# First graph layer as (A x) W instead of A (x W + b)

## The chip, the cores and the metric

The program runs on one core of one Trainium2 chip. The metric is device time in microseconds. The kernel before takes 430.83 us, the median of three runs (429.93 to 431.45).

## The reference

The input x is 64 batches of 128 nodes with 128 channels, all in float32. What matters here is the first layer, since the rest stays as it is:

```python
h = relu(einsum('ts,bsh->bth', adj, x @ Wg0 + bg0))      # first graph layer
h = relu(einsum('ts,bsh->bth', adj, h @ Wg1 + bg1))      # second graph layer
for p in 1..4:                                           # windows of p nodes
    last = lstm_last(Wih[p-1], Whh[p-1], ..., windows of h)
    h[:, last node of each window] = last
x = layernorm(x + h)
x = layernorm(x + second_network(x))                     # graph product, W1, W2, two batch norms
```

The product with `adj` runs over nodes, the one with `Wg0` over channels. They can be exchanged: adj (x Wg0 + bg0) = (adj x) Wg0 + (row sums of adj) times bg0.

## The kernel before, in words

The five engines have one instruction list each, written by hand, and meet in semaphores. An engine takes its list strictly in order, so a step that waits holds up all that stands behind it on its engine.

The graph stage fills the first 100 us. It has four rounds (`graph_round(r)` on TensorE, ScalarE and VectorE), each over 16 batches in four groups `q` of four batches. A group is one PSUM bank of 128 x 512. A round on TensorE is:

1. `xt_in` times `wg0`, 16 products of 128 columns in full float32 (`data_stationary`, line 399): the data is the stationary operand, the matrix moves. VectorE adds `bg0` on the way out (`add_bias`, line 874) and so fills `ynat`.
2. A step of the one-node LSTM (`one_step`, lines 389 to 393) of the previous round.
3. `ynat` times `adjT`, 16 products of the same kind; ScalarE takes the relu out of PSUM into `h1T` (line 646).
4. The next one-node step.
5. `h1T` times `wg1`, 16 products; VectorE adds `bg1` into `ynat` again.
6. `ynat` times `adjT` for three groups; ScalarE writes the relu, rounded, to `g_hi` (line 656), and VectorE the rest of it to `g_lo` (line 900).
7. The first one-node step of this round, the fourth group of 6, and the second step.

Full-precision products take two passes through the array each, as the trace shows them. The one-node steps work otherwise: an operand is split into a rounded part of type float32r and its rest, also float32r, and a gate is three single-pass products of 512 columns (rest of weight by rounded data, rounded by rounded, rounded by rest), with the weights stationary.

A one-node step `n` has three gates on ScalarE, then on VectorE `cell` (L880), a tanh on ScalarE (L638), and on VectorE the full result `hT` (L885), its rounded part (L890) and its rest (L894). VectorE's list interleaves these four with the steps of the round that are due: `in_turn(n, others)` issues one of `others` behind each of the four. In a round, `in_turn((r-1)*Q+1, xw)` takes the four adds of `bg0`, `in_turn((r-1)*Q+2, [])` none, and `in_turn((r-1)*Q+3, hw)` the four adds of `bg1`.

The first round has set-up besides. VectorE works out the degrees of the graph; the roots of the degrees (`degree_roots`) stand on VectorE behind the four adds of `bg0`, and TensorE needs them for one small transposition (line 434) ahead of the `wg1` products. GpSimd splits the LSTM weights (`lw_hi`, `lw_lo`; lines 362 and 364) in that time.

After the graph stage come the windows of 2 to 4 nodes, the first layer norm, and the second network.

Of the kernel before, what the change touches and what calls it, by code (L numbers as in the profile page):

```python
# [5 lines left out]
F32 = mybir.dt.float32  # L6
F32R = mybir.dt.float32r
# [4 lines left out]
P = 128  # L12
B = 64
T = 128
GB = 4
# [102 lines left out]
        self.eng.wait_ge(self.sem, self.base + self.n)  # L118


def build(nc, xT_d, xs_d, mats_d, lw_d, vecs_d, out_d):
    ctx = ExitStack()
    with ctx:
        base = nc.sbuf_base
        KB = 1024
        arena_bytes = 198 * KB
        ctx.enter_context(nc.sbuf_tensor("arena", [P, arena_bytes // 4], F32))
        start = base + (-base) % 32

        def at(name, off_kb, shape, dt=F32):  # L130

            size = 4
            for n in shape[1:]:
                size *= n
            assert off_kb * KB + size <= arena_bytes, name
            return nc.alloc_sbuf_tensor_at(name, shape, dt, offset=start + off_kb * KB)

        def sb(name, shape, dt=F32):
            return ctx.enter_context(nc.sbuf_tensor(name, shape, dt))
# [4 lines left out]
        xt_in = at("xt_in", 96, [P, Q, NT])  # L144
        ynat = at("ynat", 104, [P, Q, NT])
        h1T = at("h1T", 112, [P, Q, NT])
        g_hi = at("g_hi", 120, [P, Q, NT], F32R)
        g_lo = at("g_lo", 190, [P, Q, NT], F32R)
        lw_hi = at("lw_hi", 128, [P, 7, 512], F32R)
# [10 lines left out]
        hs_lo = at("hs_lo", 184, [P, 2, NT], F32R)  # L160
        centre = at("centre", 188, [P, P])

        x_res = at("x_res", 96, [P, 2, T, HB])
        x1 = at("x1", 0, [P, B, P])
        h1 = at("h1", 32, [P, HC, G * NT])
# [3 lines left out]

        mats = sb("mats", [P, NMAT * P + 2 * HC * P])  # L170
        vecs = sb("vecs", [P, V_END])
        wg0, bg0, adjT, adj, wg1, bg1 = (mats[:, k * P:(k + 1) * P] for k in range(NMAT))
        w1T = mats[:, NMAT * P:(NMAT + HC) * P].rearrange("p (h c) -> p h c", h=HC)
        w2T = mats[:, (NMAT + HC) * P:].rearrange("p (h c) -> p h c", h=HC)
        lbias = sb("lbias", [P, 4, 4])
        ident = sb("ident", [P, P])
        zeros = sb("zeros", [P, P])
        ahatT = sb("ahatT", [P, P])
        dsm = sb("dsm", [P, 8])
        lnst = sb("lnst", [P, 2, Q * GB, 6])  # L180
        lnsm = sb("lnsm", [P, 2, 8, Q * GB])
        st1 = sb("st1", [P, HC, G, 6])
        st2 = sb("st2", [P, G, 6])
        mv = sb("mv", [P, 3, 2])
# [135 lines left out]
        @block.sync  # L320
        def _(sp):
            sp.dma_start(mats[:, 0:P], mats_d[:, 0:P]).then_inc(first_in, 16)
            sp.dma_start(mats[:, P:NFIRST * P], mats_d[:, P:NFIRST * P]).then_inc(graph_in, 16)

            def load(r, q):
                sp.dma_start(xt_in[:, q, :].rearrange("p (b s) -> p b s", b=GB),
                             xT_d[:, batches(r * Q + q), :]).then_inc(x_in[q], 16)

            for q in range(1, Q):
                load(0, q)  # L330
            sp.dma_start(mats[:, NFIRST * P:], mats_d[:, NFIRST * P:]).then_inc(mats_in, 16)
            sp.dma_start(vecs[:, :], vecs_d).then_inc(vecs_in, 16)
            sp.dma_start(lw_raw[:, 0, :], lw_d[:, 0, :]).then_inc(lw_in[0], 16)
            sp.dma_start(lw_raw[:, 1:, :], lw_d[:, 1:, :]).then_inc(lw_in[1], 16)
            for r in range(1, ITERS):
                for q in range(Q):
                    sp.wait_ge(xw_done, (r - 1) * Q + q + 1)
                    load(r, q)

            sp.wait_ge(one.gate_done, 3 * G)  # L340
            for half in range(2):
                sp.dma_start(x_res[:, half, :, :], xs_d[:, half, :, :]).then_inc(xres_in[half], 16)

            for r in range(ITERS):
                for q in (3, 0, 1, 2) if r == 2 else (0, 1, 3, 2) if r == 3 else range(Q):
                    sp.wait_ge(*normalised(r, q))
                    own = batches(r * Q + q)
                    sp.dma_start(out_d[:, own, :], x1[:, own, :]).then_inc(out_saved, 16)
            sp.wait_ge(out_saved, 16 * G)

        @block.gpsimd
        def _(pool):

            nc.gpsimd.memset(ident[:, :], 0.0).then_inc(ident_step, 1)
            pool.wait_ge(ident_step, 1)
            nc.gpsimd.affine_select(out=ident[:, :], in_=ident[:, :], compare_op=ALU.not_equal, fill=1.0,
                                    base=0, pattern=[[-1, P]], channel_multiplier=1).then_inc(ident_step, 1)

            for k in range(7):
                if k < 2:  # L360
                    pool.wait_ge(lw_in[k], 16)
                nc.gpsimd.tensor_copy(lw_hi[:, k, :], lw_raw[:, k, :]).then_inc(lw_hi_ready, 1)
                pool.wait_ge(lw_hi_ready, k + 1)
                nc.gpsimd.tensor_tensor(lw_lo[:, k, :], lw_raw[:, k, :], lw_hi[:, k, :].bitcast(F32),
                                        ALU.subtract).then_inc(lw_ready, 1)

            pool.wait_ge(lw_ready, 7)
            nc.gpsimd.memset(centre[:, :], -1.0 / P).then_inc(centre_step, 1)
            pool.wait_ge(centre_step, 1)
            nc.gpsimd.affine_select(out=centre[:, :], in_=centre[:, :], compare_op=ALU.not_equal,  # L370
                                    fill=1.0 - 1.0 / P, base=0, pattern=[[-1, P]],
                                    channel_multiplier=1).then_inc(centre_step, 1)

            pool.wait_ge(bn_ready, 2)
            for n in range(6, G):
                nc.gpsimd.tensor_scalar(outT[:, grp(n)], outT[:, grp(n)], bnsm[:, 6, 2:3], bnsm[:, 7, 2:3],  # L376
                                        ALU.mult, ALU.add).then_inc(bn2_pool, 1)

        @block.tensor
        def _(pe):  # L380
# [31 lines left out]
            def graph_round(r):  # L412

                for q in range(Q):
                    if r or q:
                        pe.wait_ge(x_in[q], r * 16 + 16)
                    else:
                        pe.wait_ge(x_first, 16)
                    if r:
                        pe.wait_ge(g_lo_ready, (r - 1) * Q + q + 1)  # L420
                    data_stationary(q, xt_in, wg0, xw_done, None if r or q else x_in[0])
                if r:
                    one_step((r - 1) * Q + 2)
                else:
                    pe.wait_ge(graph_in, 16)
                for q in range(Q):
                    pe.wait_ge(xw_ready, r * Q + q + 1)
                    data_stationary(q, ynat, adjT, ag1_done)
                if r:
                    one_step((r - 1) * Q + 3)  # L430
                else:
# [182 lines left out]

        @block.scalar
        def _(act):
            act.dma_start(xt_in[:, 0, 0:P], xT_d[:, 0, :]).then_inc(x_first, 16)
            act.dma_start(xt_in[:, 0, P:].rearrange("p (b s) -> p b s", b=GB - 1), xT_d[:, 1:GB, :]).then_inc(x_in[0], 16)
            act.wait_ge(deg_ready, 1)
            nc.scalar.activation(dsm[:, 4:5], dsm[:, 3:4], ACT.Sqrt).then_inc(deg_root, 1)  # L620

# [16 lines left out]
                nc.scalar.activation(gg[:, n % 2, :], cell[:, n % 2, :], ACT.Tanh).then_inc(one.tanh_ready, 1)  # L638

            def graph_round(r):  # L640
                if r:
                    one_gates((r - 1) * Q + 2)
                    one_tanh((r - 1) * Q + 2)
                for q in range(Q):
                    act.wait_ge(ag1_done, r * Q + q + 1)
                    nc.scalar.activation(h1T[:, q, :], bank[q][:, :], ACT.Relu).then_inc(h1_ready, 1)
                if r:
                    one_gates((r - 1) * Q + 3)
                    one_tanh((r - 1) * Q + 3)
# [170 lines left out]
        def _(dve):  # L820
# [50 lines left out]
            def add_bias(n, b, done, ready):  # L871
# [3 lines left out]
                                bank[q][:, :].rearrange("p (k c) -> p k c", k=GB),  # L875
                                b[:, None, :].to_broadcast([P, GB, P]), ALU.add).then_inc(ready, 1)

            def one_cell(n):
                dve.wait_ge(one.gate_read, 3 * (n + 1))
                V.tensor_tensor(cell[:, n % 2, :], gi[:, n % 2, :], gg[:, n % 2, :],  # L880
                                ALU.mult).then_inc(one.cell_ready, 1)
# [29 lines left out]
                    other()  # L911

            def graph_round(r):
                xw = [lambda q=q: add_bias(r * Q + q, bg0, xw_done, xw_ready) for q in range(Q)]
                hw = [lambda q=q: add_bias(r * Q + q, bg1, hw_done, hw_ready) for q in range(Q)]
                if r == 0:
                    for other in xw:
                        other()
                    degree_roots(set_up)
                    scale_adjacency()  # L920
                    for other in hw:
                        other()
                else:
                    in_turn((r - 1) * Q + 1, xw)
                    in_turn((r - 1) * Q + 2, [])
                    in_turn((r - 1) * Q + 3, hw)
                for q in range(Q - 1):
                    relu_lo(r * Q + q)
                in_turn(r * Q, [lambda: relu_lo(r * Q + Q - 1)])
# [314 lines left out]
```

## Time and profile before

| | |
|---|---|
| runs | 430.83 us, median of 3 |
| the profiled execution | 430.48 us, span 428.7 us |
| TensorE busy | 412.4 us, 96% of the span |
| VectorE busy | 331.0 us, 77% |
| ScalarE busy | 294.2 us, 69% |
| GpSimd busy | 22.6 us, 5% |
| granted TensorE clock | 1.00 but in the last slice |
| rounds of the graph stage start at | 4.20, 24.06, 46.97, 69.73 us |

Times in rows are microseconds from the span's start. PE is TensorE, DVE VectorE, ACT ScalarE, POOL GpSimd. A row of the timeline gives the start, the length, the engine, the line of the program and what it writes from what; a count such as x32 says that equal neighbours are merged in it. In brackets stands the idle time ahead of it and what ended that. Instructions of one engine overlap by some tenths: their distance, not their length, is what a row of them takes.

### The profile page before, as it was taken

The page shows a single profiled execution, that of the slowest core. Times are in us where ns is not written, and L with a number is a line of the kernel's source. Part 1 is how long each engine was busy: PE and PEld are TensorE (multiplying, and loading weights), DVE is VectorE, ACT ScalarE, POOL GpSimd, SP SyncE. Part 2 cuts the span into 40 slices and gives each one's busy share as a digit, 9 for nine tenths or more (in the row PEclk, how much of TensorE's full clock was granted, in tenths as well). Part 3 has the DMA queues.
Part 4 walks back from the last instruction along what each step waited for, and adds up shares of the span by engine and source line. Part 5 has one row for each costly group of instructions (what it writes and reads, how often), then busy time and mean ns, then how long its engine had stood idle before and what let it go on. Part 6 is the DMA issues. An engine that isn't in the chain of part 4 may idle for free.

```text
span 428.7 us, 5730 instructions
## 1 busy us (share of the span) xinstructions
PE 412.4 (96%) x2082; PEld 328.9 (77%) x2082; DVE 331.0 (77%) x719; ACT 294.2 (69%) x534; POOL 22.6 (5%) x32
## 2 busy tenths in 40 slices
PE   9999999998999999999999999989999899899993
PEld 9999998986878888999998888868867555344762
DVE  5687768677787778778777788888699876688896
ACT  1466756686768767676767656666988988794376
POOL 2730000000000000000000000000000000000700
PEclk9999999999999999999999999999999999999998
DMA  8330300008100000000000000000000000000045
GB/s 296 136 99 1 99 2 0 2 0 341 52 0 2 1 1 2 0 2 0 0 2 0 2 1 0 2 1 0 2 0 2 2 0 2 0 0 0 2 167 224
DMA packets 5930, 15.44 MB, mean 36 GB/s; under 512 B 784, under 2 KB 1296, under 8 KB 5520
## 3 DMA queue, kind: packets, MB, share of 16 engines
q1 hardware_dynamic: 5616, 14.83, 9.3%
q8 instruction: 16, 0.26, 0.2%
q10 hardware_dynamic: 288, 0.26, 0.2%
q14 instruction: 10, 0.08, 0.1%
HBM read 10.90 MB, written 4.19 MB: 35 GB/s over the span
## 4 chain that ended last, share of the span: by engine, by line
PE 62%; DVE 23%; ACT 12%; issue 2%; DVEq 0%; ACTq 0%
PE bank L389 13%; PE bank L393 13%; PE bank L390 13%; PE bank L399 10%; PE bank L594 6%; PE bank L532 3%; ACT x L797 2%; DVE lnst L1150 2%; DVE x_res L986 2%; DVE hbuf L965 2%; ACT gg L684 1%; DVE cell L952 1%; DVE gi L950 1%; DVE st L1071 1%; PE bank L513 1%
## 5 line engine op out<-in xcount | busy, mean ns | idle before, releaser
L389 PE MATMUL bank<-h_hi,lw_lo 128*128 128x512 f32 (+1 forms) x182 | 70.9, 390 | 2.7 <-ACT x L688 1.6
L390 PE MATMUL bank<-h_hi,lw_hi 128*128 128x512 f32 (+1 forms) x182 | 70.8, 389 | 0.0
L393 PE MATMUL bank<-h_lo,lw_hi 128*128 128x512 f32 (+1 forms) x182 | 70.7, 388 | 0.0
L684 ACT ACTIVATE gg<-cell 128x512 f32<-128x512 f32 (+1 forms) x50 | 30.6, 613 | 53.5 <-DVE cell L952 39.8
L389 PE MATMUL bank<-hs_hi,lw_lo 128*128 128x512 f32 (+1 forms) x128 | 49.6, 388 | 1.1 <-DVE hs_hi L978 1.1
L623 ACT ACTIVATE gi<-bank,lbias 128x512 f32<-128x512 f32 (+1 forms) x66 | 44.0, 667 | 7.8 <-PE bank L393 6.3
L393 PE MATMUL bank<-hs_lo,lw_hi 128*128 128x512 f32 (+1 forms) x128 | 49.2, 385 | 0.0
L390 PE MATMUL bank<-hs_hi,lw_hi 128*128 128x512 f32 (+1 forms) x128 | 48.9, 382 | 0.0
L623 ACT ACTIVATE go<-bank,lbias 128x512 f32<-128x512 f32 (+1 forms) x66 | 44.6, 675 | 0.0
L623 ACT ACTIVATE gg<-bank,lbias 128x512 f32<-128x512 f32 (+1 forms) x66 | 44.3, 671 | 0.0
L389 PEld LDWEIGHTS bank<-h_hi,lw_lo 128*128 128x128 f32 x182 | 34.2, 188 | 10.5 <-ACT x L688 1.8
L393 PEld LDWEIGHTS bank<-h_lo,lw_hi 128*128 128x128 f32 x182 | 34.2, 188 | 6.9
L390 PEld LDWEIGHTS bank<-h_hi,lw_hi 128*128 128x128 f32 x182 | 34.2, 188 | 6.5
L965 DVE TENSOR_TENSOR hbuf<-go,gg 128x512 f32<-128x512 f32 (+1 forms) x36 | 24.0, 668 | 19.6 <-ACT gg L684 19.6
L399 PE MATMUL bank<-mats,ynat 128*128 128x128 f32 x256 | 30.5, 275 | 0.0
L399 PEld LDWEIGHTS bank<-mats,ynat 128*128 128x128 f32 x256 | 30.1, 192 | 0.6
L532 PE MATMUL bank<-aggT,mats 128*128 128x512 f32 x64 | 29.2, 597 | 0.5 <-ACT aggT L693 0.5
L594 PE MATMUL bank<-hr,mats 128*128 128x512 f32 x64 | 27.7, 594 | 1.5 <-ACT hr L774 1.5
L389 PEld LDWEIGHTS bank<-hs_hi,lw_lo 128*128 128x128 f32 x128 | 24.0, 188 | 6.0 <-DVE hs_hi L978 2.0
L393 PEld LDWEIGHTS bank<-hs_lo,lw_hi 128*128 128x128 f32 x128 | 24.0, 188 | 5.5 <-DVE hs_lo L980 1.2
L376 POOL TENSOR_SCALAR outT<-outT,bnsm 128x512 f32<-128x512 f32 x10 | 7.9, 805 | 373.8 <-DVE bnsm L1118 373.8
L623 ACT ACTIVATE gf<-bank,lbias 128x512 f32<-128x512 f32 (+1 forms) x32 | 21.1, 661 | 9.2 <-PE bank L393 8.5
(124 smaller groups left out, 772.0 us busy)
## 6 DMA issues: line engine op xcount, KB each, us to landing
x_res<-xs_dram SPq DMA_DIRECT2D x2, 2048.0 KB, 9.4
out_dram<-x SPq DMA_DIRECT2D x16, 256.0 KB, 2.0
xt_in<-xT_dram SPq DMA_DIRECT2D x15, 256.0 KB, 3.7
lw_raw<-lw_dram SPq DMA_DIRECT2D x1, 1536.0 KB, 8.4
mats<-mats_dram SPq DMA_DIRECT2D x1, 384.0 KB, 5.3
lw_raw<-lw_dram SPq DMA_DIRECT2D x1, 256.0 KB, 5.1
xt_in<-xT_dram ACTq DMA_DIRECT2D x1, 192.0 KB, 3.3
mats<-mats_dram SPq DMA_DIRECT2D x1, 192.0 KB, 3.0
```

The source lines that it names most:

```text
L389: nc.tensor.matmul(out, lw_lo[:, wk, cols], hi, start=start, stop=False)
L390: nc.tensor.matmul(out, lw_hi[:, wk, cols], hi, start=False, stop=False)
L393: return nc.tensor.matmul(out, lw_hi[:, wk, cols], lo, start=False, stop=stop)
L399: last = nc.tensor.matmul(bank[q][:, k * P:(k + 1) * P], data[:, q, k * P:(k + 1) * P], moving, start=True, stop=True)
L532: nc.tensor.matmul(w1_bank(r, q, h)[:, :], w1T[:, h, :], aggT[:, q, :], start=True, stop=True).then_inc(w1_done, 1)
L594: last = nc.tensor.matmul(bank[q][:, :], w2T[:, h, :], hr[:, q, h, :], start=h == 0, stop=h == HC - 1)
L623: nc.scalar.activation(out, src, ACT.Tanh if g == TANH_G else ACT.Sigmoid, bias=lbias[:, p - 1, g:g + 1]).then_inc(done, 1)
L684: nc.scalar.activation(gg[:, s, 0:n], cell[:, s, 0:n], ACT.Tanh).then_inc(w.tanh_ready, 1)
L797: last = nc.scalar.activation(x1[:, r * Q * GB + c, :], sum_bank(r, q)[:, k * P:(k + 1) * P], ACT.Copy, scale=lnsm[:, r % 2, 4, c:c + 1])
L965: V.tensor_tensor(h_places(s, k)[0], wb(go[:, s, :], p), wb(gg[:, s, :], p), ALU.mult).then_inc(w.h_full, 1)
L986: V.tensor_tensor(early(x_res, half, i), early(x_res, half, i), early(hT, half, i), ALU.add).then_inc(early_sum, 1)
L1150: ln2.then(V.bn_stats(lnst[:, r % 2, q * GB + k, :], sum_bank(r, q)[:, k * P:(k + 1) * P]))
```

## The change

The first layer becomes (A x) W. `xT`, with channels on the partitions, is replaced by `xn`, the same array with nodes on the partitions, so that the 16 full-precision products of step 1 take `adjT` as the moving operand and give A x with channels on the partitions. ScalarE copies that, rounded, to `ax_hi`, VectorE subtracts it from the bank into `ax_lo`, and step 3 becomes per group three single-pass products with `Wg0` stationary, split once by GpSimd into `w0_hi` and `w0_lo`. The bias is now per channel times the row sum of `adj`: one product of `bg0` and `adjT` in the first round, kept in SBUF as `rowbias` (in the place of the zeros for the warm-up), which VectorE adds on the way out of PSUM. ScalarE takes the relu in place in SBUF. Buffers: `ax_hi` lies where `ynat` does, `ax_lo` where `h1T` does; in `mats` the two adjacency matrices now come first, `Wg0` and `bg0` third and fourth.

```diff
+            pool.wait_ge(graph_in, 16)
+            nc.gpsimd.tensor_copy(w0_hi[:, :], wg0).then_inc(w0_hi_ready, 1)
+            pool.wait_ge(w0_hi_ready, 1)
+            nc.gpsimd.tensor_tensor(w0_lo[:, :], wg0, w0_hi[:, :].bitcast(F32), ALU.subtract).then_inc(w0_ready, 1)
...
-                    data_stationary(q, xt_in, wg0, xw_done, None if r or q else x_in[0])
+                    data_stationary(q, xt_in, adjT, ax_done, None if r or q else x_in[0])
                 if r:
                     one_step((r - 1) * Q + 2)
                 else:
                     pe.wait_ge(graph_in, 16)
+                    nc.tensor.matmul(bank[5][:, 0:P], bg0, adjT, start=True, stop=True).then_inc(rowbias_done, 1)
+                    pe.wait_ge(w0_ready, 1)
                 for q in range(Q):
-                    pe.wait_ge(xw_ready, r * Q + q + 1)
-                    data_stationary(q, ynat, adjT, ag1_done)
+                    pe.wait_ge(ax_hi_ready, r * Q + q + 1)
+                    pe.wait_ge(ax_lo_ready, r * Q + q + 1)
+                    nc.tensor.matmul(bank[q][:, :], w0_lo[:, :], ax_hi[:, q, :], start=True, stop=False)
+                    nc.tensor.matmul(bank[q][:, :], w0_hi[:, :], ax_hi[:, q, :], start=False, stop=False)
+                    nc.tensor.matmul(bank[q][:, :], w0_hi[:, :], ax_lo[:, q, :],
+                                     start=False, stop=True).then_inc(l1_done, 1)
...
             def graph_round(r):
+                for q in range(Q):
+                    act.wait_ge(ax_done, r * Q + q + 1)
+                    if r:
+                        act.wait_ge(ag2_done, r * Q)
+                    nc.scalar.activation(ax_hi[:, q, :], bank[q][:, :], ACT.Copy).then_inc(ax_hi_ready, 1)
                 if r:
                     one_gates((r - 1) * Q + 2)
                     one_tanh((r - 1) * Q + 2)
                 for q in range(Q):
-                    act.wait_ge(ag1_done, r * Q + q + 1)
-                    nc.scalar.activation(h1T[:, q, :], bank[q][:, :], ACT.Relu).then_inc(h1_ready, 1)
+                    act.wait_ge(l1_ready, r * Q + q + 1)
+                    nc.scalar.activation(h1T[:, q, :], h1T[:, q, :], ACT.Relu).then_inc(h1_ready, 1)
...
+            def part_lo(n):
+                q = n % Q
+                dve.wait_ge(ax_hi_ready, n + 1)
+                V.tensor_tensor(ax_lo[:, q, :], bank[q][:, :], ax_hi[:, q, :].bitcast(F32),
+                                ALU.subtract).then_inc(ax_lo_ready, 1)
+            def add_rowbias(n):
+                q = n % Q
+                dve.wait_ge(l1_done, n + 1)
+                V.tensor_tensor(h1T[:, q, :].rearrange("p (k t) -> p k t", k=GB),
+                                bank[q][:, :].rearrange("p (k t) -> p k t", k=GB),
+                                rowbias[:, None, :].to_broadcast([P, GB, P]), ALU.add).then_inc(l1_ready, 1)
...
                 if r == 0:
-                    for other in xw:
+                    for other in lo:
+                        other()
+                    dve.wait_ge(rowbias_done, 1)
+                    V.tensor_copy(rowbias[:, :], bank[5][:, 0:P]).then_inc(rowbias_ready, 1)
+                    dve.wait_ge(rowbias_ready, 1)
+                    for other in l1:
                         other()
                     degree_roots(set_up)
...
-                    in_turn((r - 1) * Q + 1, xw)
-                    in_turn((r - 1) * Q + 2, [])
+                    in_turn((r - 1) * Q + 1, lo)
+                    in_turn((r - 1) * Q + 2, l1)
                     in_turn((r - 1) * Q + 3, hw)
```

VectorE in the second round, from the cell of the round's second one-node step (numbers behind names are buffers): before, the four operations of that step stand alone, and the next step follows.

```order
L880 TENSOR_TENSOR cell_63<-gi_59,gg_61 128x512
L885 TENSOR_TENSOR hT_49<-go_62,gg_61 128x128x4
L890 CAST h_hi_50<-hT_49 128x128x4
L894 TENSOR_TENSOR h_lo_51<-hT_49,h_hi_50 128x128x4
L880 TENSOR_TENSOR cell_63<-gi_59,gg_61 128x512
L874 TENSOR_TENSOR ynat_53<-bank0,mats 128x512
L885 TENSOR_TENSOR hT_49<-go_62,gg_61 128x128x4
L874 TENSOR_TENSOR ynat_53<-bank1,mats 128x512
```

Now the four adds of the row sum (`h1T`, with `rowbias` under the name `zeros`) stand between them:

```order
L919 TENSOR_TENSOR cell_65<-gi_61,gg_63 128x512
L913 TENSOR_TENSOR h1T_54<-bank0,zeros 128x512
L924 TENSOR_TENSOR hT_49<-go_64,gg_63 128x128x4
L913 TENSOR_TENSOR h1T_54<-bank1,zeros 128x512
L929 CAST h_hi_50<-hT_49 128x128x4
L913 TENSOR_TENSOR h1T_54<-bank2,zeros 128x512
L933 TENSOR_TENSOR h_lo_51<-hT_49,h_hi_50 128x128x4
L913 TENSOR_TENSOR h1T_54<-bank3,zeros 128x512
L919 TENSOR_TENSOR cell_65<-gi_61,gg_63 128x512
L898 TENSOR_TENSOR ynat_53<-bank0,mats 128x512
L924 TENSOR_TENSOR hT_49<-go_64,gg_63 128x128x4
L898 TENSOR_TENSOR ynat_53<-bank1,mats 128x512
```

The subtractions into `ax_lo` take the places that the adds of `bg0` had one step earlier; the adds of `bg1` keep theirs, behind the next cell.

ScalarE at the same place, from the tanh of the step before; `gi`, `gg`, `go` are a step's gates. Before:

```order
L638 ACTIVATE gg<-cell 128x512
L623 ACTIVATE gi<-bank,lbias 128x512
L623 ACTIVATE gg<-bank,lbias 128x512
L623 ACTIVATE go<-bank,lbias 128x512
L638 ACTIVATE gg<-cell 128x512
L646 ACTIVATE h1T<-bank 128x512 x4
L623 ACTIVATE gi<-bank,lbias 128x512
```

And now:

```order
L657 ACTIVATE gg<-cell 128x512
L664 ACTIVATE ax_hi<-bank 128x512 x4
L642 ACTIVATE gi<-bank,lbias 128x512
L642 ACTIVATE gg<-bank,lbias 128x512
L642 ACTIVATE go<-bank,lbias 128x512
L657 ACTIVATE gg<-cell 128x512
L670 ACTIVATE h1T<-h1T 128x512 x4
L642 ACTIVATE gi<-bank,lbias 128x512
```

The four copies are new ahead of the gates; the relus keep their place, ahead of the next step's gates, but read SBUF, which VectorE has filled.

VectorE in the first round, where the roots of the degrees (`dsm`, `anorm`) stand. Before:

```order
L874 TENSOR_TENSOR ynat<-bank,mats 128x512 x4
L826 RECIPROCAL dsm<-dsm 128x1
L831 RECIPROCAL dsm<-dsm 128x1
L832 SCALAR_TENSOR_TENSOR dsm<-dsm 128x1
L834 SCALAR_TENSOR_TENSOR dsm<-dsm 128x1
L859 MEMSET anorm 128x128
L861 TENSOR_SCALAR anorm<-anorm,dsm 128x128
```

And now:

```order
L906 TENSOR_TENSOR ax_lo<-bank,ax_hi 128x512 x4
L960 COPY zeros<-bank 128x128
L913 TENSOR_TENSOR h1T<-bank,zeros 128x512 x4
L850 RECIPROCAL dsm<-dsm 128x1
L855 RECIPROCAL dsm<-dsm 128x1
```

Between the first layer's first pass and the roots there stand five operations more.

## Rows read from the trace of the kernel before

**Rows 1.** Busy time by stretch: PE, PEld, DVE, ACT, POOL, clock, DMA share, GB/s.

```profile
24.06:46.97 22.91, 22.84 (x166) 21.13 (x165) 18.01 (x30) 15.37 (x27) 1.38 (x3) 1.00 0.14 47
46.97:69.73 22.76, 22.76 (x165) 21.12 (x164) 16.82 (x29) 14.64 (x25) 0.00 (x0) 1.00 0.15 48
```

**Rows 2.** Timeline of TensorE in round 2: start, length, engine, line, what.

```profile
46.97 3.73 PE L399 MATMUL bank<-mats,xt_in 128*128 128x128 f32 x32
...
56.08 0.48 PE L389 MATMUL bank<-g_hi,lw_lo 128*128 128x512 f32 x1
...
58.22 3.73 PE L399 MATMUL bank<-mats,h1T 128*128 128x128 f32 x32
61.79 2.84 PE L399 MATMUL bank<-mats,ynat 128*128 128x128 f32 x24
64.61 0.50 PE L389 MATMUL bank<-g_hi,lw_lo 128*128 128x512 f32 x1
```

**Rows 3.** Timeline of VectorE in round 2.

```profile
48.13 0.68 DVE L880 TENSOR_TENSOR cell<-gi,gg 128x512 f32<-128x512 f32 x1
...
59.14 0.69 DVE L880 TENSOR_TENSOR cell<-gi,gg 128x512 f32<-128x512 f32 x1 [2.36 <-ACT go L623]
...
61.74 0.41 DVE L890 CAST h_hi<-hT 128x512 fp32r<-128x512 f32 x1
62.08 0.68 DVE L874 TENSOR_TENSOR ynat<-bank,mats 128x512 f32<-128x512 f32 x1
...
63.88 1.27 DVE L900 SCALAR_TENSOR_TENSOR g_lo<-bank,g_hi 128x512 fp32r<-128x512 f32 x2
```

**Rows 4.** Timeline of ScalarE in round 2.

```profile
48.85 0.63 ACT L638 ACTIVATE gg<-cell 128x512 f32<-128x512 f32 x1 [0.82 <-DVE cell L880]
...
54.78 2.18 ACT L646 ACTIVATE h1T<-bank 128x512 f32<-128x512 f32 x4
...
59.87 0.63 ACT L638 ACTIVATE gg<-cell 128x512 f32<-128x512 f32 x1 [0.76 <-DVE cell L880]
...
68.97 0.67 ACT L623 ACTIVATE gi<-bank,lbias 128x512 f32<-128x512 f32 x1
69.54 0.68 ACT L623 ACTIVATE gg<-bank,lbias 128x512 f32<-128x512 f32 x1
```

**Rows 5.** Groups by line on ScalarE: count, busy us, mean ns, idle before.

```profile
L774 ACT ACTIVATE hr<-h,bnsm 128x512 f32<-128x512 f32 x32 | 22.9, 799 | 1.5 <-DVE bnsm L1118 1.1 <-PE bank L594 0.4
```

**Rows 6.** Timeline of VectorE at the start of round 1.

```profile
24.50 0.99 DVE L885 TENSOR_TENSOR hT<-go,gg 128x512 f32<-128x512 f32 x1
...
26.60 0.68 DVE L880 TENSOR_TENSOR cell<-gi,gg 128x512 f32<-128x512 f32 x1
```

**Rows 7.** Timeline of the first round: VectorE, GpSimd and TensorE.

```profile
9.15 0.69 DVE L874 TENSOR_TENSOR ynat<-bank,mats 128x512 f32<-128x512 f32 x1 [0.20 <-PE bank L399]
...
9.76 0.15 DVE L826 RECIPROCAL dsm<-dsm 128x1 f32<-128x1 f32 x1
...
10.09 1.04 DVE L832 SCALAR_TENSOR_TENSOR dsm<-dsm 128x1 f32<-128x1 f32 x1
...
11.62 0.29 DVE L861 TENSOR_SCALAR anorm<-anorm,dsm 128x128 f32<-128x128 f32 x1
...
9.85 1.27 POOL L364 TENSOR_TENSOR lw_lo<-lw_raw,lw_hi 128x512 fp32r<-128x512 f32 x1
...
13.59 1.27 POOL L364 TENSOR_TENSOR lw_lo<-lw_raw,lw_hi 128x512 fp32r<-128x512 f32 x1
...
12.52 0.39 PE L434 MATMUL bank<-ident,anorm 128*128 128x128 f32 x2
```

**Rows 8.** TensorE's first and last products, and the last stretches' clock.

```profile
1.05 3.36 PE L384 MATMUL bank<-zeros 128*128 128x128 f32 x14 [1.05 <-DVE zeros L822]
...
421.11 1.05 PE L610 MATMUL bank<-centre,outT 128*128 128x128 f32 x8
...
426.00:427.00 1.00, 0.00 (x0) 0.00 (x0) 0.00 (x0) 0.00 (x0) 0.00 (x0) 0.70 0.61 231
```

More of the change, by code:

```diff
@@ L118, in settle, with build @@
         self.eng.wait_ge(self.sem, self.base + self.n)
-def build(nc, xT_d, xs_d, mats_d, lw_d, vecs_d, out_d):
+def build(nc, xn_d, xs_d, mats_d, lw_d, vecs_d, out_d):
     ctx = ExitStack()
@@ L125, in build @@
         KB = 1024
-        arena_bytes = 198 * KB
+        arena_bytes = 199 * KB
         ctx.enter_context(nc.sbuf_tensor("arena", [P, arena_bytes // 4], F32))
@@ L135, in at @@
             assert off_kb * KB + size <= arena_bytes, name
-            return nc.alloc_sbuf_tensor_at(name, shape, dt, offset=start + off_kb * KB)
+            return nc.alloc_sbuf_tensor_at(name, shape, dt, offset=start + int(off_kb * KB))
         def sb(name, shape, dt=F32):
@@ L146, in build @@
         h1T = at("h1T", 112, [P, Q, NT])
+        ax_hi = at("ax_hi", 104, [P, Q, NT], F32R)
+        ax_lo = at("ax_lo", 112, [P, Q, NT], F32R)
         g_hi = at("g_hi", 120, [P, Q, NT], F32R)
@@ L161, in build @@
         centre = at("centre", 188, [P, P])
+        w0_hi, w0_lo = at("w0_hi", 198, [P, P], F32R), at("w0_lo", 198.5, [P, P], F32R)
+        lnsm = at("lnsm", 198, [P, 2, 8, Q * GB])
         x_res = at("x_res", 96, [P, 2, T, HB])
@@ L171, in build @@
         vecs = sb("vecs", [P, V_END])
-        wg0, bg0, adjT, adj, wg1, bg1 = (mats[:, k * P:(k + 1) * P] for k in range(NMAT))
+        adjT, adj, wg0, bg0, wg1, bg1 = (mats[:, k * P:(k + 1) * P] for k in range(NMAT))
         w1T = mats[:, NMAT * P:(NMAT + HC) * P].rearrange("p (h c) -> p h c", h=HC)
@@ L176, in build @@
         ident = sb("ident", [P, P])
-        zeros = sb("zeros", [P, P])
+        rowbias = zeros = sb("zeros", [P, P])
         ahatT = sb("ahatT", [P, P])
@@ L180, in build @@
         lnst = sb("lnst", [P, 2, Q * GB, 6])
-        lnsm = sb("lnsm", [P, 2, 8, Q * GB])
         st1 = sb("st1", [P, HC, G, 6])
@@ L199, in build @@
         drow_ready, ahat_ready = sem("drow_ready"), sem("ahat_ready")
-        xw_done, xw_ready = sem("xw_done"), sem("xw_ready")
-        ag1_done, h1_ready = sem("ag1_done"), sem("h1_ready")
+        w0_hi_ready, w0_ready = sem("w0_hi_ready"), sem("w0_ready")
+        rowbias_done, rowbias_ready = sem("rowbias_done"), sem("rowbias_ready")
+        ax_done, ax_hi_ready, ax_lo_ready = sem("ax_done"), sem("ax_hi_ready"), sem("ax_lo_ready")
+        l1_done, l1_ready, h1_ready = sem("l1_done"), sem("l1_ready"), sem("h1_ready")
         hw_done, hw_ready = sem("hw_done"), sem("hw_ready")
@@ L326, in load @@
                 sp.dma_start(xt_in[:, q, :].rearrange("p (b s) -> p b s", b=GB),
-                             xT_d[:, batches(r * Q + q), :]).then_inc(x_in[q], 16)
+                             xn_d[:, batches(r * Q + q), :]).then_inc(x_in[q], 16)
             for q in range(1, Q):
@@ L336, in _ @@
                 for q in range(Q):
-                    sp.wait_ge(xw_done, (r - 1) * Q + q + 1)
+                    sp.wait_ge(ax_done, (r - 1) * Q + q + 1)
                     load(r, q)
@@ L616, in _ @@
         def _(act):
-            act.dma_start(xt_in[:, 0, 0:P], xT_d[:, 0, :]).then_inc(x_first, 16)
-            act.dma_start(xt_in[:, 0, P:].rearrange("p (b s) -> p b s", b=GB - 1), xT_d[:, 1:GB, :]).then_inc(x_in[0], 16)
+            act.dma_start(xt_in[:, 0, 0:P], xn_d[:, 0, :]).then_inc(x_first, 16)
+            act.dma_start(xt_in[:, 0, P:].rearrange("p (b s) -> p b s", b=GB - 1), xn_d[:, 1:GB, :]).then_inc(x_in[0], 16)
             act.wait_ge(deg_ready, 1)
@@ L913, in graph_round @@
             def graph_round(r):
-                xw = [lambda q=q: add_bias(r * Q + q, bg0, xw_done, xw_ready) for q in range(Q)]
+                lo = [lambda q=q: part_lo(r * Q + q) for q in range(Q)]
+                l1 = [lambda q=q: add_rowbias(r * Q + q) for q in range(Q)]
                 hw = [lambda q=q: add_bias(r * Q + q, bg1, hw_done, hw_ready) for q in range(Q)]
                 if r == 0:
-                    for other in xw:
+                    for other in lo:
[4 more added lines that the diff above has]
+                    for other in l1:
                         other()
@@ L1227 @@
     arrays = {
-        "xT": np.ascontiguousarray(a(x).transpose(2, 0, 1)),
+        "xn": np.ascontiguousarray(a(x).transpose(1, 0, 2)),
         "xs": np.ascontiguousarray(a(x).reshape(2, HB, T, P).transpose(3, 0, 2, 1)),
         "mats": np.ascontiguousarray(np.concatenate(
-            [a(L0_gnn_Wg0), row(L0_gnn_bg0), adj.T, adj, a(L0_gnn_Wg1), row(L0_gnn_bg1),
+            [adj.T, adj, a(L0_gnn_Wg0), row(L0_gnn_bg0), a(L0_gnn_Wg1), row(L0_gnn_bg1),
              a(L1_gnn_W1).T, w2], axis=1)),
```

## The prediction

> **What bounds the kernel now.** I read the busy times by stretch first, then TensorE's timeline in one round, then VectorE's and ScalarE's beside it, then the first round. The change touches only the graph stage, the first 100 us or so. In rounds 1 to 3 TensorE is busy 22.76 of 22.76 us in round 2, and 22.84 of 22.91 in round 1, at granted clock 1.00; VectorE has 16.82 and ScalarE 14.64 in round 2 [rows 1]. The reader is to see a TensorE that never waits, beside two engines with some 6 and 8 us to spare. The share hides the order, however. In round 2, which begins at 46.97, VectorE's cell of step 7 is at 59.14 after 2.36 us idle for a gate on ScalarE, and TensorE is by then still in `wg1`'s products (58.22), with 2.65 us to go before it needs the first biased group at 61.79 [rows 2, 3]. That lead of some 2 us is all the slack that the two engines have where it counts.
>
> **What goes and comes on TensorE.** Sixteen full-precision products take 61.79 - 58.22 = 3.57 us; nine one-pass products of 512 columns stand between 56.08 and 58.22, 0.23 us each [rows 2]. The new second half of the layer is 12 one-pass products, 2.76 us: 0.81 us less per round, 3.2 us in four, less some 0.2 us for the one row-sum product of the first round (two passes at 3.57/32 us each). The first half stays 16 products. That is the whole gain, if nothing waits.
>
> **What comes on the other engines.** Before, the layer cost each round 4 adds on VectorE and 4 relus on ScalarE. Now ScalarE makes 4 copies and 4 relus in place, VectorE 4 subtractions and 4 adds: 4 more on each, 0.60 us apart on VectorE (1.27 - 0.68 for two) and 0.52 on ScalarE ((2.18 - 0.63)/3 for four) [rows 3, 4]. None of the new forms is in the trace word for word. The copy out of PSUM is a relu out of PSUM without the relu (the four in 2.18), the subtraction and the add are near twins of what made `g_lo` and `ynat` (0.6 to 0.68); the relu in place is between the tanh from SBUF at 0.63 [rows 4] and the relu with factors at 0.80 [rows 5]. I take 0.63, the nearer, as the new relu has no factors.
>
> **A round walked, from rows.** Times are from the first x product, 46.97 in round 2. The spacings are: VectorE 0.60, its cast 0.34 (61.74 to 62.08), ScalarE 0.52 for copies and 0.57 for gates (68.97 to 69.54); a step that waits for another engine starts 0.03 after the end of what it waits for, so 0.72 after a VectorE start (59.14 to 59.87), 0.66 after a tanh, 0.72 after a gate [rows 3, 4].
> - Tanh of step 5 at +1.88 as now (48.85). The four copies follow it on ScalarE, the first at +2.45. VectorE: subtraction 0 at 3.08, then full, 1, cast, 2, low part, 3 at 6.42, cell of step 6 at 7.02. TensorE needs part 3 at about 7.7 and has it at 7.14: no wait yet.
> - Step 6's tanh 7.74. VectorE: add 0 at 7.62, full 8.40, add 1 9.00, cast 9.60, add 2 9.94, low part 10.54, add 3 11.14. Relu 3 on ScalarE at 11.86. Step 7's gates stand behind that relu: 12.43, 13.00, 13.57. In the kernel now the relus need only TensorE, and run at +7.81 (54.78) [rows 4].
> - So the cell of step 7 is at 14.29, where it now is at 12.17 (59.14). VectorE's first add of `bg1` stands behind that cell: 14.89, ready at 15.61. TensorE is done with the `wg1` products at 3.57 + 2.07 + 2.76 + 2.07 + 3.57 = 14.04 and waits 1.57. The next adds, between full, cast and low part, are ready at 16.99 and 17.93: waits of 0.5 and 0.05. Low part 17.81, add 3 18.41, low part of the next step's input 19.01, there at 19.73; TensorE waits 0.9 for it. Now it starts that step at 64.61, +17.64 [rows 2].
> - From there to the next round nothing changes. A round is 19.73 - 17.64 = **2.1 us longer**. In TensorE's terms: waits of 3.0 in place of 0.1, against 0.8 saved. Rounds 2 and 3 are alike: 4.2 us.
>
> Round 1 starts worse. Its cell of step 1 is now at 26.60, +2.54 [rows 6], against +1.16 in round 2; some 0.3 of that is a product of 0.99 us in place of 0.69 that runs beside GpSimd's last split, which a later round 0 escapes. So +2.24, and all of the walk is 1.08 later: the next step at 20.81 against 17.79 now (41.85, 5.12 before 46.97, as 64.61 is 5.12 before 69.73). **3.0 us longer.**
>
> **Round 0.** Its x products end as now. VectorE's last add of `bg0` is at 9.15 and the roots of the degrees begin at 9.76; their scaled row is done at 11.91, 0.6 before TensorE comes to its transposition at 12.52 [rows 7]. Now the last copy on ScalarE takes the add's place at 9.15, the last subtraction follows at 9.78, the row-sum copy at 10.38 (some 0.3), and then four adds, which each have their products by then, from 10.68. The roots begin at about 13.1, 3.3 later. They take 2.15, of which a scalar operation has 1.04 where the reciprocal ahead of it has 0.15, and it ends just as a GpSimd subtraction does (9.85 + 1.27) [rows 7]. Without that the roots take 1.27. So the transposition is at 14.4 to 15.3 in place of 12.52, and TensorE stands idle for some 3 us after its last one-pass product, at about 11.9. In the walk that scalar operation starts at about 13.4, just ahead of GpSimd's subtraction at 13.59; if it slips behind it, it ends at 14.86, and the transposition is at 15.6. Bounds 1.9 and 3.1, I take **2.5**, the middle. All behind it keeps its distance.
> The Trainium skill has a rule for such a block (SBUF — State Buffer, "SBUF: two separate sides"): a VectorE operation with two SBUF inputs and a GpSimd operation that reads SBUF lock each other out for a whole instruction, and whoever starts first has the port. The rows at 10.09 and 9.85 agree. By it the operation at 13.4 would go first and the term would be 2.0; with a slip of 0.2 us it would be 3.1.
>
> What is hidden: the split of `wg0` on GpSimd (two operations, a quarter as wide as the 1.27 of [rows 7]) starts with the matrices at about 4.2 and is done by 6.8 at the worst, 2 us before its first use. Loads of x still have a round's time. The tail of the stage (cells 13 to 15) is a chain of VectorE and ScalarE that the change does not touch; it moves as a whole.
>
> **The sum.** 2.5 + 3.0 + 2.1 + 2.1 = 9.7 us. The profiled execution took 430.48 us; the median of the runs is 430.83, 0.35 above. 430.48 + 9.7 = 440.2, and by the median **440.5**. A round's walk has some 22 steps; 0.03 on each is 0.6 a round, 2 in three rounds (0.2 a round more if the relu is 0.80), and round 0 has 0.6 each way. Its own range is 438.0 to 443.2.
>
> **Rivals.**
> *TensorE sets the time and the rest hides (faster, 427.8).* 3.2 - 0.2 = 3.0 off 430.83. For it: with four more each, VectorE has 16.82 + 2.4 = 19.2 and ScalarE 14.64 + 2.1 = 16.7 us of work in a round that TensorE would do in 22.0. It decides if step 7's cell comes before about +12.7, so that its add is ready by 14.04: it needs gates that do not stand behind relu 3, and both queues are strictly in order. Chance 0.04.
> The Trainium skill (Perfetto Trace Analysis, "Identifying the Most-Contended Engine") would have the engine with the highest occupancy optimized first, which here is TensorE; by that alone the change is worth its 3.0 us. The waits of the walk are what speaks against it.
>
> *Only round 0 pays (no change, 430.9).* If rounds 1 to 3 keep their waits under 0.1 us, 2.5 is lost once and 0.8 won three times: 430.83 + 2.5 - 2.4. For it: the copies and subtractions, as walked, are early enough. Against: the relu, which TensorE alone released, now has VectorE's adds ahead of it. Chance 0.04.
>
> *The clock falls in round 0's hole (444).* At the program's end the clock is at 0.70 as a mean between 426 and 427, so it fell from 2.4 to 1.2 GHz some 4 us after the last product ended at 422.16, and the very first products take 3.36/14 = 0.24 us a pass [rows 8] against 0.112 later. The hole is about 3 us, shorter than that. If it falls, the `wg1` products behind it take 7.1 in place of 3.57: 3.6 more, 444.1. Chance 0.10.
>
> The forecast has 0.82. The range reaches from 437.8 to 443.6: it leaves out the two faster cases, most of the third, and a little of the forecast's own. No change, within 0.3% (1.3 us, about what a measurement of this kernel can tell), is the second rival's, 0.03 of its 0.04; faster 0.04; slower 0.93.
>
> **What would show it.** Right: TensorE's wait ahead of the first product of the second adjacency pass, 1 to 2 us in rounds 1 to 3, released by the add of `bg1`, and another of about 0.9 ahead of the next step's first gate; rounds of 24.8 us; step 7's gates directly behind relu 3; a hole of some 3 us ahead of the transposition in round 0; the new products at 0.23 us. Wrong: rounds at 22 us, TensorE without waits, a relu or subtraction over 0.8 us, or a granted clock under 1.00 before 30 us. A wait at the part-3 product in rounds 2 and 3 would say that the copies are later than walked.

## The result, and the profile after

The changed kernel takes 442.01 us (median of 4 runs, 440.70 to 442.91) against 430.86 before: a ratio of 1.0263, 95% interval 1.0233 to 1.0293. It is slower by 11.2 us; 440.5 was forecast, with a range of 437.8 to 443.6. The profiled execution took 440.70 us, span 438.8: 10.2 above the profiled execution of before.

Busy time by stretch, round 2 of the graph stage (PE, PEld, DVE, ACT, POOL, clock, DMA share, GB/s), which answers to [rows 1]:

```profile
53.66:78.44 24.78, 22.52 (x145) 20.00 (x144) 18.84 (x33) 16.77 (x29) 0.00 (x0) 1.00 0.14 43
```

TensorE is no longer busy throughout: 22.52 of 24.78, in a round that was 22.76 long. VectorE has 2.0 us more work and ScalarE 2.1 (2.4 and 2.1 were counted), and both are still far from full.

TensorE's timeline of that round, which answers to [rows 2]:

```profile
53.66 3.73 PE L412 MATMUL bank<-mats,xt_in 128*128 128x128 f32 x32
...
64.08 3.73 PE L412 MATMUL bank<-mats,h1T 128*128 128x128 f32 x32
69.20 1.16 PE L412 MATMUL bank<-mats,ynat 128*128 128x128 f32 x8 [1.39 <-DVE ynat L898]
70.59 2.09 PE L412 MATMUL bank<-mats,ynat 128*128 128x128 f32 x16 [0.23 <-DVE ynat L898]
73.32 0.50 PE L402 MATMUL bank<-g_hi,lw_lo 128*128 128x512 f32 x1 [0.64 <-DVE g_lo L939]
```

The `wg1` products begin at +10.42 where +11.25 was, so the saving of 0.83 is there. Then come the waits, for the first add of `bg1`, for the next, and for `g_lo`. (The bracket counts from the modelled end of a product; by distance the first wait is 69.20 - 64.08 - 3.57 = 1.55.) The LSTM step that began at +17.64 begins at 73.32 - 53.66 = +19.66.

What released them, on VectorE and ScalarE, which answers to [rows 3, 4]:

```profile
64.74 0.69 DVE L913 TENSOR_TENSOR h1T<-bank,zeros 128x512 f32<-128x512 f32 x1
...
65.46 0.63 ACT L670 ACTIVATE h1T<-h1T 128x512 f32<-128x512 f32 x1 [0.57 <-DVE h1T L913]
65.99 0.67 ACT L642 ACTIVATE gi<-bank,lbias 128x512 f32<-128x512 f32 x1
...
67.85 0.69 DVE L919 TENSOR_TENSOR cell<-gi,gg 128x512 f32<-128x512 f32 x1 [2.43 <-ACT go L642]
68.46 0.68 DVE L898 TENSOR_TENSOR ynat<-bank,mats 128x512 f32<-128x512 f32 x1
```

The reader follows one chain: the last add of the row sum at +11.08, the last relu at +11.80, behind it the gates of step 7, behind these the cell at +14.19, behind that the add of `bg1`. VectorE sits idle for 2.43 us in the midst of it. The eight passes that the add needs began at 64.08 and take 0.9 us, but the add stands behind the cell in VectorE's list, and the cell waits for a gate.

The first round, which answers to [rows 7]:

```profile
12.32 0.15 DVE L850 RECIPROCAL dsm<-dsm 128x1 f32<-128x1 f32 x1
...
12.65 0.57 DVE L856 SCALAR_TENSOR_TENSOR dsm<-dsm 128x1 f32<-128x1 f32 x1
...
13.71 0.93 DVE L885 TENSOR_SCALAR anorm<-anorm,dsm 128x128 f32<-128x128 f32 x1
...
12.60 0.61 POOL L375 CAST lw_hi<-lw_raw 128x512 fp32r<-128x512 f32 x1 [1.71 <-DMA lw_raw<-lw_dram]
13.29 1.26 POOL L377 TENSOR_TENSOR lw_lo<-lw_raw,lw_hi 128x512 fp32r<-128x512 f32 x1
...
14.79 0.77 PE L453 MATMUL bank<-ident,anorm 128*128 128x128 f32 x2 [3.49 <-DVE anorm L885]
15.34 4.83 PE L412 MATMUL bank<-mats,h1T 128*128 128x128 f32 x32
```

TensorE waits 3.49 us for the roots, and the 32 passes behind the hole take 4.83 us where they took 3.73. The busy times around it give the reason in their sixth value, the granted clock:

```profile
11.60:14.00 2.40, 0.00 (x0) 0.00 (x0) 2.13 (x8) 1.46 (x3) 1.32 (x2) 1.00 1.00 382
15.00:17.00 2.00, 2.00 (x10) 2.00 (x11) 0.90 (x2) 0.00 (x0) 1.92 (x3) 0.50 0.00 0
18.00:20.00 2.00, 2.00 (x20) 2.00 (x19) 1.38 (x2) 0.00 (x0) 1.92 (x3) 1.00 0.00 0
```

After doing nothing from 11.3 on, TensorE works at 1.2 GHz, 10 passes in two microseconds where later 20 go.

The ledger, by the starts of the rounds (27.75, 53.66, 78.44) and the cells of step 12 (101.22 against 90.47): round 0 +3.7, round 1 +3.0 (25.91 against 22.91), rounds 2 and 3 +2.0 each; 10.7 in all at that cell. The later stages give back 0.6, in this pair of executions; why is not known.

### The profile page after: what moved, and what is told of

The parts are those of the page before. It is cut to its first block, busy times and chain, and to the rows that moved or that the text cites. A ratio compares the mean times of both kernels' runs of the same rounds, so it can differ in the third digit from the quotient of the medians.

```text
span 438.8 us, 5637 instructions
## 1 busy us (share of the span) xinstructions
PE 411.7 (94%) x2004; PEld 324.4 (74%) x2004; DVE 339.9 (77%) x736; ACT 302.2 (69%) x550; POOL 22.9 (5%) x34
## 4 chain that ended last, share of the span: by engine, by line
PE 46%; DVE 35%; ACT 13%; issue 3%; DMA 1%; DVEq 0%; ACTq 0%; SPq 0%
PE bank L402 11%; PE bank L406 11%; PE bank L403 10%; PE bank L613 6%; PE bank L551 3%; DVE hT L924 2%; PE bank L412 2%; DVE ax_lo L906 2%; DVE h_lo L933 2%; DVE hbuf L1010 2%; ACT gg L708 2%; DVE cell L919 2%; ACT x L821 2%; DVE lnst L1195 2%; DVE h1T L913 2%
## 5 line engine op out<-in xcount | busy, mean ns | idle before, releaser
L403 PEld LDWEIGHTS bank<-hs_hi,lw_hi 128*128 128x128 f32 x128 | 24.1, 188 | 3.9
L995 DVE TENSOR_TENSOR gi<-gi,gg 128x512 f32<-128x512 f32 (+1 forms) x32 | 21.2, 663 | 7.0 <-ACT gg L642 7.0
```

The source lines that it names most:

```text
L403: nc.tensor.matmul(out, lw_hi[:, wk, cols], hi, start=False, stop=False)
L995: V.tensor_tensor(i, i, g, ALU.mult).then_inc(w.term, 1)
```

## The experiments

Two theories stood against each other. By the order theory, the waits come from where steps stand in the two strictly ordered lists: the roots behind the adds, the gates behind the relus, the adds of `bg1` behind the cell. By the load theory, VectorE and ScalarE have been given more than they can hide. All ratios are to the kernel before, run on the same chip.

### Roots first

```diff
                 if r == 0:
+                    degree_roots(set_up)
                     for other in lo:
...
                     for other in l1:
                         other()
-                    degree_roots(set_up)
```

> The changed kernel, with the roots of the degrees on VectorE ahead of the first round's four subtractions instead of behind its four adds. Order theory (the hole in round 0 is only the queue position of the roots, and the clock falls because of the hole): the transposition follows the last one-pass product at once, the hole of 3.5 us goes, the granted clock stays at 1.00, the wg1 products take 3.7 us instead of 4.8; round 0 is 4 us shorter, rounds 1 to 3 stay at 25.9, 24.8 and 24.8; about 438 us. Load theory (VectorE simply has too much to do in round 0): the roots only change places with other work, the products behind start at most 1 us earlier, 441 us. Clock theory by itself (the fall is not due to the hole): clock still at half for some us near 14, 439.4 us.

Measured: 437.93 us, ratio 1.0181 (1.0166 to 1.0196), 0.8% of the 2.6 gone. In its trace round 1 begins at 23.55 where it was 27.75:

```profile
11.76 0.38 PE L453 MATMUL bank<-ident,anorm 128*128 128x128 f32 x2
12.21 3.81 PE L412 MATMUL bank<-mats,h1T 128*128 128x128 f32 x32
```

No wait, and the passes at full rate: the hole was the place of the roots, and the slow passes came with the hole. The same operations run, so the load theory falls for round 0. The rounds after it did not stay as expected, though. Round 1 took 26.30, and round 2 25.48 in place of 24.8. There the clock fell again, in another place, behind the wait for the add of `bg1`. TensorE's timeline:

```profile
65.41 1.16 PE L412 MATMUL bank<-mats,ynat 128*128 128x128 f32 x8 [1.44 <-DVE ynat L898]
66.79 3.48 PE L412 MATMUL bank<-mats,ynat 128*128 128x128 f32 x16 [0.23 <-DVE ynat L898]
```

And the busy times of one microsecond in these passes, with the clock again as the sixth value:

```profile
68.00:69.00 1.00, 1.00 (x6) 1.00 (x6) 1.00 (x3) 0.39 (x1) 0.00 (x0) 0.50 0.00 0
```

The same 16 passes took 2.09 us in the changed kernel's profile, so the fall stretched them by 1.4 us. The round became only 0.7 longer (25.48 against 24.78), as `g_lo`, for which TensorE waited 0.64 us behind these passes, was by then there. So the waits of the later rounds can cost more than their length, in some rounds of some executions.

### Gates between the relus

```diff
                 for q in range(Q):
                     act.wait_ge(l1_ready, r * Q + q + 1)
                     nc.scalar.activation(h1T[:, q, :], h1T[:, q, :], ACT.Relu).then_inc(h1_ready, 1)
+                    if r and q < 3:
+                        one_gate((r - 1) * Q + 3, q)
                 if r:
-                    one_gates((r - 1) * Q + 3)
                     one_tanh((r - 1) * Q + 3)
```

> The changed kernel, with ScalarE's three gates of the round's third LSTM step between the relus of rounds 1 to 3 (relu, gate, relu, gate, relu, gate, relu) instead of behind them; the same instructions. Order theory (the gates behind the last relu, and the adds of bg1 behind the cell, make the wait): rounds 1 to 3 take 23.5, 22.8 and 22.8 us instead of 25.9, 24.8 and 24.8, TensorE's wait for the first add of bg1 goes, one of about 0.9 us ahead of the next LSTM step stays; 436 us. Load theory (four more operations each on VectorE and ScalarE are too many): rounds stay within 0.5 us, 441 to 442 us. Round 0 as in the changed kernel under both.

Measured: 435.21 us, ratio 1.0116 (1.0101 to 1.0131); rounds of 23.73, 22.81 and 22.8 us. On ScalarE in round 2, which starts at 51.98 here, a gate now stands ahead of the last relu, and TensorE waits only for `g_lo`:

```profile
62.97 0.63 ACT L674 ACTIVATE h1T<-h1T 128x512 f32<-128x512 f32 x1
63.49 0.69 ACT L642 ACTIVATE go<-bank,lbias 128x512 f32<-128x512 f32 x1
64.06 0.64 ACT L674 ACTIVATE h1T<-h1T 128x512 f32<-128x512 f32 x1
...
65.96 3.08 PE L412 MATMUL bank<-mats,ynat 128*128 128x128 f32 x24
69.67 0.50 PE L402 MATMUL bank<-g_hi,lw_lo 128*128 128x512 f32 x1 [0.64 <-DVE g_lo L944]
```

With the same instructions, 6 of the 11 us are gone. That is the order theory's, in place and size.

### No add of the row sum

```diff
                 for q in range(Q):
-                    act.wait_ge(l1_ready, r * Q + q + 1)
-                    nc.scalar.activation(h1T[:, q, :], h1T[:, q, :], ACT.Relu).then_inc(h1_ready, 1)
+                    act.wait_ge(l1_done, r * Q + q + 1)       # rounds 1 to 3
+                    nc.scalar.activation(h1T[:, q, :], bank[q][:, :], ACT.Relu).then_inc(h1_ready, 1)
...
-                    in_turn((r - 1) * Q + 2, l1)
+                    in_turn((r - 1) * Q + 2, [])
```

> The changed kernel without the add of the row sum in rounds 1 to 3 (the bias of the first layer is left out there): ScalarE takes the relu straight out of PSUM, as soon as TensorE is done. VectorE has four operations fewer a round, ScalarE as many as before. Order theory: relus and gates run as early as in the kernel before, rounds of 23.5, 22.7 and 22.7 us, the same as with the gates between the relus, with the wait of 0.9 us ahead of the next LSTM step left; 436 us. Load theory: as the load on VectorE is back to that of the kernel before, TensorE's saving shows whole, rounds of 22.0 us, 434 us.

Measured: 434.16 us, ratio 1.0097 (1.0080 to 1.0114). The time alone would speak for the load theory, which had 434. The rounds do not: 23.76, 22.63 and 22.6 us, not 22.0, and the wait that the order theory left is where it was:

```profile
64.76 2.92 PE L412 MATMUL bank<-mats,ynat 128*128 128x128 f32 x24
68.31 0.50 PE L402 MATMUL bank<-g_hi,lw_lo 128*128 128x512 f32 x1 [0.64 <-DVE g_lo L943]
```

Its round 0 was 1.2 us shorter than the last run's (round 1 begins at 27.04 and 28.25) with the same code there, which is the difference between the two profiled executions (433.87 and 435.05). The x products ended 0.35 earlier, and the roots took 1.28 us where they took 2.08 in the last run, as none of their operations was held up:

```profile
12.77 0.14 DVE L860 SCALAR_TENSOR_TENSOR dsm<-dsm 128x1 f32<-128x1 f32 x1
...
13.40 0.32 DVE L889 TENSOR_SCALAR anorm<-anorm,dsm 128x128 f32<-128x128 f32 x1
```

### Products in the hole

```diff
                     pe.wait_ge(ident_step, 2)
+                    for _ in range(14):
+                        nc.tensor.matmul(bank[6][:, 0:P], ident[:, :], ident[:, :], start=True, stop=True)
                     pe.wait_ge(dinv_ready, 1)
```

> The changed kernel with 14 products of the identity by itself on TensorE in the hole of the first round, ahead of the transposition; their result is not used. Theory: the clock falls to half because TensorE does nothing there; with the products it stays at 1.00, the transposition still waits until about 14.8, the wg1 products of round 0 take 3.7 instead of 4.8 us, 1.4 us less in all, about 440.5 us. Rival: the 4.8 us are something else (the slot of the products behind the hole), and the time stays at 442.

Measured: 439.98 us, ratio 1.0229 (1.0214 to 1.0245), 0.3% below the changed kernel's ratio, 1.5 us. The two intervals overlap, so the time alone does not show a gain; the trace does. TensorE in round 0:

```profile
11.89 3.29 PE L453 MATMUL bank<-ident 128*128 128x128 f32 x28
15.40 0.49 PE L455 MATMUL bank<-ident,anorm 128*128 128x128 f32 x2 [0.23 <-DVE anorm L887]
15.73 3.74 PE L412 MATMUL bank<-mats,h1T 128*128 128x128 f32 x32
```

The transposition comes no earlier, and the passes behind it take 3.74 in place of 4.83. From the end of the x products (8.93 here, 8.16 in the changed kernel) to round 1 it is 18.1 us, where it was 19.6. The fall in round 0 was due to TensorE doing nothing. In this execution too the clock fell later, in round 3, where 16 passes behind such a wait took 3.63 us.

### Both moves

The first two edits together.

> The changed kernel with both moves: the roots first in round 0, the gates between the relus in rounds 1 to 3. Order theory: the two costs are at different places and add up; no wait over 1 us is left on TensorE in the graph stage, the clock stays at 1.00, rounds 1 to 3 take 23.5, 22.8 and 22.8 us; 431 us, within 0.3% of the kernel before, as the wait of 0.9 us ahead of an LSTM step eats what TensorE saves. Load theory: the moves share one gain, 434 to 435 us.

Measured: 431.44 us, ratio 1.0026 (1.0016 to 1.0037). The costs add up: 2.6% less the 0.8 of the first and the 1.5 of the second leaves 0.3. No clock fall stands in its trace. Rounds 2 and 3 took 22.8 us as expected; round 1 took 24.7, not 23.5: VectorE's first `hT` took 1.67 us there, which the last run explains.

### All moves

```diff
-                    in_turn((r - 1) * Q + 3, hw)
+                    n = (r - 1) * Q + 3
+                    one_cell(n); hw[0](); one_full(n); hw[1](); hw[2](); hw[3]()
+                    relu_lo(r * Q); one_hi(n); relu_lo(r * Q + 1); one_lo(n); relu_lo(r * Q + 2)
-                for q in range(Q - 1):
+                for q in range(0 if r else Q - 1):
                     relu_lo(r * Q + q)
```

> As the run with both moves, and in rounds 1 to 3 VectorE makes the rest of the next step's input (g_lo) ahead of the rounded part and the rest of the previous step's result, which only the windows need much later, and the adds of bg1 ahead of these too. Order theory: the wait of 0.9 us goes as well, rounds of 22.5, 21.8 and 21.8 us, TensorE's saving of 0.8 us a round shows whole; 428 us, faster than the kernel before by 2 to 2.5 us. Load theory: VectorE's queue only moves the wait elsewhere, 430 to 431 us.

Measured: 428.52 us, ratio 0.9961 (0.9948 to 0.9975). Round 2 (22.76 before, 24.78 as changed):

```profile
47.10:68.95 21.85, 21.85 (x146) 19.81 (x144) 18.86 (x33) 16.57 (x29) 0.00 (x0) 1.00 0.15 49
```

TensorE is full again, and 0.9 us shorter. VectorE does the same work as in the slow kernel (18.86 us, 18.84 there), in a round 3 us shorter. The load was never the bound. Round 1 took 23.89, not the 22.5 expected.

### The third move in the kernel before

> The kernel before with the third move alone (VectorE makes g_lo ahead of the parts of the previous step's result). Both theories: TensorE waits only 0.1 to 0.2 us a round there, so 0.4 to 0.6 us less at most, 429.7 us; rounds of 22.6 us. If this is as fast as the changed kernel with all moves, the change of the layer itself is worth nothing.

Measured: 429.21 us, ratio 0.9975 (0.9965 to 0.9985); rounds of 22.6 us. That is 1.0 us less than before, where 0.4 to 0.6 was expected; its rounds 1 to 3 are 0.6 us shorter together than in before's trace, and the rest stays open. So of the 1.7 us that all moves win over the kernel before, 1.0 is a move that needs no change of the layer. The layer itself, with the other moves, is worth some 0.7 us on top (the two intervals touch), where TensorE saves some 3 us. What eats most of the rest is round 1, 23.89 us with all moves against 22.61 here:

### Rounded parts on ScalarE

```diff
             for k in range(7):
...
+                if k < 3:
                     nc.gpsimd.tensor_copy(lw_hi[:, k, :], lw_raw[:, k, :]).then_inc(lw_hi_ready, 1)
+                else:
+                    pool.wait_ge(lw_hi_act, k - 2)
...
+                    act.wait_ge(lw_in[1], 16)                 # round 0, behind the relus
+                    for k in range(3, 7):
+                        nc.scalar.activation(lw_hi[:, k, :], lw_raw[:, k, :], ACT.Copy).then_inc(lw_hi_act, 1)
```

> As the run with all moves, and in round 0 ScalarE, which waits there, makes four of the seven rounded parts of the LSTM weights that GpSimd made; GpSimd keeps the subtractions and is done about 3 us earlier, near 22. Theory (VectorE's first hT, 1.67 us instead of 0.69, was held by GpSimd's last subtraction, which reads SBUF too): hT takes 0.69 us, the cell of step 1 is a good 0.9 us earlier, round 1 takes 22.5 to 22.9 instead of 23.9 us, 427.5 us. Rival (hT is slow there for another reason, or the wait comes back later in round 1): round 1 stays at 23.9 us, 428.5 us.

Measured: 427.87 us, ratio 0.9938 (0.9925 to 0.9950), the fastest of all. In the run with all moves VectorE's first `hT` and GpSimd's last subtraction were:

```profile
23.82 1.67 DVE L929 TENSOR_TENSOR hT<-go,gg 128x512 f32<-128x512 f32 x1
...
23.68 1.27 POOL L377 TENSOR_TENSOR lw_lo<-lw_raw,lw_hi 128x512 fp32r<-128x512 f32 x1
```

and here:

```profile
24.29 0.69 DVE L937 TENSOR_TENSOR hT<-go,gg 128x512 f32<-128x512 f32 x1
...
15.25 6.23 POOL L381 TENSOR_TENSOR lw_lo<-lw_raw,lw_hi 128x512 fp32r<-128x512 f32 x5
```

GpSimd is done at 21.5, `hT` takes 0.69, and round 1 takes 22.78 in place of 23.89. The rival falls. Round 1 is still 0.9 longer than round 2 (21.86). This move was not run in the kernel before, where round 1 is no longer than round 2 once the third move is in (22.61 and 22.62).

## Why the prediction came out as it did

**The saving on TensorE** (0.81 a round): the `wg1` products begin 0.83 earlier in round 2. Right, and worth something only once the waits are gone, as the run with all moves shows. The price was read a little low (2.14/9 is 0.24, not 0.23), but the new products did run at 0.23.

**The round walked** (2.1 longer, waits of 1.57, 0.5, 0.05 and 0.9): 2.0, and the cell of step 7 at +14.19 where 14.29 was walked, the LSTM step at +19.66 where 19.73 was. The walk worked because it gave every operation a place in its own engine's list and read only distances from the rows. Moving the gates and nothing else took the first wait away. The last one went when `g_lo` and the adds of `bg1` were moved together ahead of the parts of the previous result; which of the two it needed was not run apart.

**Round 1** (3.0 longer): 25.91 against 22.91. The point that its start escapes GpSimd's last split held here, as round 0 was long; in the runs that shortened round 0 it came back, with 0.99 us for `hT` in the first experiment and 1.67 with both moves and with all, where before had 0.99 [rows 6].

**Round 0** (2.5) is the step that failed, a term mis-sized. Counted from the end of the x products (8.16 in this execution, 8.95 before), round 1 begins 4.5 us later than before, not 2.5. Of that, 3.1 is the wait for the roots, as much as the upper bound of the sum's own term, but not by the way that the bound was worked out. The place of the roots was right (4.16 behind the x products, 0.81 before). GpSimd then held two operations of the chain: the scalar one for 0.4 us, which ran beside the rounding at 12.60 and not beside the subtraction behind it, and the scaling of `anorm` (0.93 in place of 0.29 in [rows 7]) for 0.6. In the four traced executions with the roots behind the adds, this one among them, the transposition comes 2.0, 2.8, 2.9 and 3.1 us later than before, counted in the same way. The bounds of 1.9 and 3.1 held, and where GpSimd's operations fall makes the difference between them.

The other 1.4 is the clock, for which the sum had nothing. It was put down as a rival with a chance of 0.10 and 3.6 us, because the one idle stretch in the rows that had a fall was longer than the hole. It fell after less than that, and stayed low for less than all of the products behind it.

A lucky start hid part of the miss: the ledger has 3.7 against 2.5, as the x products ended 0.8 us earlier than in before's execution, which the forecast did not have. They did not begin much earlier (4.10 against 4.20). Before's first eight passes stand 0.21 us apart, as those of the warm-up do, and the rest 0.11; here the passes ran at 0.11 from the start. Before, and now:

```profile
4.20 4.91 PE L399 MATMUL bank<-mats,xt_in 128*128 128x128 f32 x32
...
4.68 3.64 PE L412 MATMUL bank<-mats,xt_in 128*128 128x128 f32 x30 [0.20 <-DMA xt_in<-xn_dram]
```

Over the ten executions with a trace the x products end between 8.16 and 9.35 us, whatever the kernel. So the sum for the profiled execution, 440.2 against 440.70 measured, came closer than its terms: 2.0 too little in round 0 stands against 0.8 from the start and 0.6 from the later stages, none of them forecast.

**The rivals.** That TensorE sets the time: not here, but in rounds 2 and 3 of the run with all moves. That only round 0 pays: excluded by the rounds. That the clock falls: it does, beside the forecast and not in its place. The median is 11.2 above before's and the profiled execution 10.2; whether clock falls in the later rounds make that difference is not settled, as only one execution has a trace. The mean granted clock of the four runs, 0.987 to 0.995, is no higher than the 0.995 to 0.998 of the runs with both moves and with all moves. But the longest of the four (442.91) has the same 0.995 as the shortest (440.70), so the clock is not all of it.

## What to carry to other kernels

Shortening the full engine's work while lengthening the chain through two half-idle ones can lose, since with lists in order a step is late by what stands ahead of it, not by what its engine has to do in sum. Before such a change, walk one round with the places in each list, and look for what stands behind a step that has just been given a new releaser: here three gates behind four relus cost 6 of the 11 us, and moving them cost nothing. Then the order can be mended, and the saving shows.

## What the runs showed of the hardware

The granted clock fell after shorter idle stretches than expected. It fell in a hole of 3.5 us (round 0), and in round 2 of the first experiment behind waits of 1.44 and 0.23 us. A fall there stretched the passes by 1.4 us (3.48 - 2.09) and the round by 0.7. It was not seen in every round with such a wait (in none of the changed kernel's own rounds 1 to 3), and what decides it is open.

VectorE and GpSimd hold each other up in SBUF: 1.67 us for a product of 0.69, and 1.04 for a scalar operation [rows 7] that took 0.14 in the run without the add. The other way round, in the run with all moves GpSimd's rounding at 22.51 took 1.09 us, where its others took 0.61, beside VectorE's cell at 22.30. The Trainium skill (SBUF — State Buffer, "SBUF: two separate sides") has both engines share a port pair that one locks for a whole instruction. The traces agree: the `hT` that began at 23.82, while GpSimd's subtraction ran from 23.68 to 24.95, ended 0.54 us behind that, at 25.49, and had its plain length of 0.69 once the subtraction was out of the way.
